# A fused token, attention and LoRA layer: opening, joint and end reordered, one tile of taps less made in transposed form

**Profile.** The page is one execution under the profiler, slowest core; times in us unless marked ns, Lnnn a source line. Parts: engine busy times, 40 slices in busy tenths (PEclk is TensorE's granted clock), DMA queues, the critical chain, the costliest instruction groups (busy, mean ns, idle before and its releaser), DMA issues.

```text
span 660.5 us, 8346 instructions
## 1 busy us (share of the span) xinstructions
PE 583.8 (88%) x3182; PEld 500.4 (76%) x3182; DVE 399.4 (60%) x652; ACT 299.5 (45%) x510; POOL 103.3 (16%) x167
## 2 busy tenths in 40 slices
PE   0596997799889899999989966869899999999995
PEld 0585885688778778888855855859788989998994
DVE  4566689699799897634454865324444644654512
ACT  0775336725825733435653945142353443443310
POOL 7882033015114112033100000000000000000000
PEclk9997999989989999999989987979999999999998
DMA  8640113222432535399315752733345344345211
GB/s 324 233 151 0 65 49 110 96 95 96 132 123 97 156 125 161 102 321 329 115 50 109 206 115 65 186 102 96 96 128 138 118 130 138 116 143 144 68 62 64
DMA packets 52661, 85.16 MB, mean 129 GB/s; under 512 B 5147, under 2 KB 38299, under 8 KB 52494
## 3 DMA queue, kind: packets, MB, share of 16 engines
q1 hardware_dynamic: 50414, 80.44, 39.8%
q10 hardware_dynamic: 2208, 4.19, 1.9%
HBM read 42.67 MB, written 31.47 MB: 112 GB/s over the span
## 4 chain that ended last, share of the span: by engine, by line
PE 45%; DVE 18%; ACT 13%; DMA 12%; SPq 6%; issue 3%; POOL 2%; DVEq 0%; ACTq 0%
PE acc L1261 11%; PE acc L1263 10%; PE acc L1262 10%; DMA h_t<-mid_x 7%; SPq L331 6%; ACT d_t L667 4%; PE side L1286 4%; ACT d_t L666 3%; DMA q_t<-d_t 3%; ACT d_t L674 2%; PE tp L1238 2%; DVE dT L931 2%; DMA out_dram<-h_t 1%; PE side L1377 1%; DVE rtmp L1002 1%
## 5 line engine op out<-in xcount | busy, mean ns | idle before, releaser
L1261 PE MATMUL acc<-w_hi,d_hi 128*128 128x512 f32 (+2 forms) x640 | 249.8, 390 | 20.5 <-DVE d_lo L908 7.1
L1263 PE MATMUL acc<-w_hi,d_lo 128*128 128x512 f32 (+2 forms) x640 | 240.3, 375 | 0.0
L1262 PE MATMUL acc<-w_lo,d_hi 128*128 128x512 f32 (+2 forms) x640 | 239.9, 375 | 0.0
L1261 PEld LDWEIGHTS acc<-w_hi,d_hi 128*128 128x128 f32 x640 | 124.2, 194 | 42.2 <-issue 12.9
L1263 PEld LDWEIGHTS acc<-w_hi,d_lo 128*128 128x128 f32 x640 | 123.3, 193 | 21.3
L1262 PEld LDWEIGHTS acc<-w_lo,d_hi 128*128 128x128 f32 x640 | 124.1, 194 | 11.1
L666 ACT ACTIVATE d_t<-h_t 128x1024 f32<-128x1024 f32 x40 | 42.4, 1060 | 109.8 <-DMA h_t<-mid_x 103.4
L931 DVE STREAM_TRANSPOSE dT<-q_t 128x1024 f32<-128x1024 f32 x20 | 45.4, 2272 | 71.2 <-DMA q_t<-d_t 71.2
L714 ACT ACTIVATE kst<-side 128x512 f32<-128x512 f32 x32 | 18.8, 598 | 70.2 <-PE side L1286 70.1
L576 POOL TENSOR_TENSOR ltmp<-c_im,lead 128x1024 f32<-128x1024 f32 x12 | 23.8, 1987 | 166.9 <-DVE left L1026 166.9
L667 ACT ACTIVATE d_t<-h_t,sc 128x1024 f32<-128x1024 f32 x40 | 46.1, 1152 | 1.3
(11 more groups left out here) (183 smaller groups left out, 798.0 us busy)
## 6 DMA issues: line engine op xcount, KB each, us to landing
q_t<-d_t SPq DMA_DIRECT2D x80, 128.0 KB, 3.4
out_dram<-h_t SPq DMA_DIRECT2D x19, 512.0 KB, 2.7
taps<-kst SPq DMA_DIRECT2D x16, 512.0 KB, 3.4
h_t<-taps SPq DMA_DIRECT2D x16, 512.0 KB, 3.4
mid_x<-h_t SPq DMA_DIRECT2D x16, 512.0 KB, 2.8
h_t<-mid_x SPq DMA_DIRECT2D x16, 512.0 KB, 4.0
m_nat<-in_L_attn_mask_dram SPq DMA_DIRECT2D x8, 512.0 KB, 6.7
w_nat<-in_L_attn_weight_dram SPq DMA_DIRECT2D x8, 512.0 KB, 5.4
```

The source lines that it names most:

```text
L1261: mm(dst, l_hi, r_hi, start=start, stop=False)
L1262: mm(dst, l_hi, r_lo, start=False, stop=False)
L1263: return mm(dst, l_lo, r_hi, start=False, stop=stop)
```

**Old kernel.**

| | before |
|---|---|
| median time | 658.04 us |
| profiled execution, its own time | 662.49 us |
| its span | 660.5 us |
| mean granted TensorE clock | 0.965 |
| PE busy | 583.8 us (88%) |
| VectorE busy | 399.4 us (60%) |
| ScalarE busy | 299.5 us (45%) |
| GpSimd busy | 103.3 us (16%) |
| DMA, mean | 129 GB/s |

**Reference program.**

```python
dt = exp(log_dt);  A = -exp(inv_A_real) + 1j * A_imag;  dtA = A * dt[:, None]
Cc = B * C * (exp(dtA) - 1.0) / A                      # C comes from x
K = 2.0 * einsum('chn,hnl->chl', Cc, exp(dtA[:, :, None] * arange(1024))).real
h = concatenate([K, txt], axis=1)                      # (16, 160, 1024) float32
w_masked = weight * (block_sums(mask, 32, 32) > 0)
h = h + layernorm(h) @ w_masked.T
n = layernorm(h)
A_eff = einsum('bn,nri->bri', gate, lora_A);  B_eff = einsum('bn,nor->bor', gate, lora_B)
h = h + n @ kernel + bias + (n @ A_eff.T) @ B_eff.T + (n @ lora_A_shared.T) @ lora_B_shared.T
```

**Patch.** In the opening, the mask loads go one ahead and the load of x goes last; both polynomial exponentials move from GpSimd to VectorE, one before the first mask sum and one after it; ScalarE centres the first two weight tiles before it waits for the turns that GpSimd works out; the statistics of tiles 0 and 1 go behind the weights. PE's order of block sums, weight tiles and mode transposes changes with it. In the taps, only tile 4 (tap tile 0) is made in transposed form; tile 5 is transposed from the rows read back from memory. At the joint, `d_t` becomes two buffers, and statistics write to a buffer that the hops do not read; half of the split of the stage-two weight goes into the iteration before; the last rows of stage one are added before the rest of that split; hops, loads of rows and loads of `up_w` are issued in another order. At the end, the low part of the last tile's low-rank rows is taken together with that of the tile before it. Smaller buffers for the LoRA transposes are laid out anew.

```diff
...
@@ -150,8 +151,10 @@
         as_raw = place("as_raw", [P, D], F32, X0 + 2 * KB)
         bs_nat = after("bs_nat", [P, OPB, RANK], F32)
         bs_dup = after("bs_dup", [P, OPB, 3, RANK], F32)
-        d_t = place("d_t", [P, D], F32, X0 + 10 * KB)
-        assert at["end"] <= X0 + 14 * KB
+        assert at["end"] <= X0 + 10 * KB
+
+        d_t = [place(f"d_t{i}", [P, D], F32, o) for i, o in enumerate((X0 + 10 * KB, X0 + 2 * KB))]
+        spare = place("spare", [P, D], F32, X0 + 6 * KB)
...
@@ -237,12 +240,14 @@
         TAPS = {3: (0, 1), 4: (2,), 5: (3,), 6: (4,), 7: (5, 6), 8: (7,), 9: (8,), 10: (9, 10), 11: (11,),
                 12: (12,), 13: (13,), 14: (14,), 15: (15,)}
-        DIRECT = (0, 1)
+        DIRECT = (0,)
         UNITS = ["w0", "w1", "w2", "w3", "t0", "t1", "w4", "w5", "w6", "w7"] + [f"t{t}" for t in range(2, T1)]
         NALT = 10
         W2_ORDER = (4, 5, 6, 7, 0, 1, 2, 3)
+        NEARLY = 4
+
         def unit(kind, i):
             return UNITS.index(f"{kind}{i}")
...
@@ -264,6 +269,10 @@
         TWO, LONE = (1, 2, 0, 1), (3, 0, 3, 0)
+
+        def low_tiles(g):
+
+            return {T1: (), TILES - 1: (g - 1, g), TILES: ()}.get(g, (g - 1,))
         def down_col(n):
...
@@ -325,11 +334,13 @@
             def hop(t):
                 sp.wait_ge(d_ok, t - T1 + 1)
+                if t == T1 + 1:
+                    sp.wait_ge(up_out[0], 64)
                 if t >= T1 + 2:
                     sp.wait_ge(tr_ok, t - T1 - 1)
                 for i in range(4):
                     sp.dma_start(q_t[t % 2][32 * i:32 * (i + 1), :, :].rearrange("p q k -> p (q k)"),
-                                 d_t[:, 2 * P * i:2 * P * (i + 1)]).then_inc(q_in[t % 2], 16)
+                                 d_t[t % 2][:, 2 * P * i:2 * P * (i + 1)]).then_inc(q_in[t % 2], 16)
             def store_last(t):
...
@@ -362,11 +373,12 @@
             load_m(3)
             load_w(3)
             nat1(1)
+            load_m(4)
             for i in range(4, KC):
-                load_m(i)
+                if i + 1 < KC:
+                    load_m(i + 1)
                 load_w(i)
-                if i == 5:
-                    sp.dma_start(x_nat[:, :, :, :], x.rearrange("c h n z -> h c n z")).then_inc(x_in, 16)
+            sp.dma_start(x_nat[:, :, :, :], x.rearrange("c h n z -> h c n z")).then_inc(x_in, 16)
             nat1(2)
             nat1(3)
...
@@ -419,40 +432,33 @@
                 sp.dma_start(up_w[3 * RANK:KX, batches, :].bitcast(F32),
                              bias_d.unsqueeze(1).to_broadcast([2, 2, D])).then_inc(up_in[s], 16)
-            for g in range(T1, TILES + 1):
+
+            nat2(T1 + 3)
+            sp.wait_ge(gemm_ok, T1)
+            for i in range(2):
+                sp.wait_ge(up_out[i], 64)
+            sp.wait_ge(bi_out, 32)
+            up_load(0)
+            store_mid(T1 - 1)
+            hop(T1 + 2)
+            up_load(1)
+            nat2(T1 + 4)
+            hop(T1 + 3)
+            up_load(2)
+            hop(T1 + 4)
+            store_out(T1)
+            up_load(3)
+            for g in range(T1 + 2, TILES + 1):
                 if g + 3 < TILES:
                     nat2(g + 3)
-                if g == T1:
-                    sp.wait_ge(gemm_ok, T1)
-                    for i in range(2):
-                        sp.wait_ge(up_out[i], 64)
-                    sp.wait_ge(bi_out, 32)
-                    up_load(0)
-                    up_load(1)
-                    store_mid(g - 1)
-                    hop(g + 2)
-                elif g == TILES:
+                if g == TILES:
                     store_last(g - 1)
                 else:
...
@@ -527,16 +528,7 @@
             then(G.tensor_tensor(A(14), A(8), A(8), ALU.mult))
             then(G.tensor_tensor(A(15), A(0), A(0), ALU.mult))
             G.tensor_tensor(A(14), A(14), A(15), ALU.add).then_inc(den_ok, 1)
-            then(G.tensor_scalar(A(9), A(8), dt, -1.0, ALU.mult, ALU.mult))
-            exp_parts(G, then, fused, A(9), N, A(5), A(6), A(7), pint[:, 0:N])
-            tk = pint[:, 0:N].bitcast(F32)
-            then(G.tensor_tensor(A(11), A(7), tk, ALU.mult))
-            fused(A(11), tk, -1.0, A(11), ALU.add, ALU.add)
-
-            pool.wait_ge(k_ev, 1)
...
@@ -560,6 +552,9 @@
             then(G.tensor_tensor(A(18), b_im, A(15), ALU.mult))
             then(G.tensor_tensor(modes_in[:, 5, 0, :], A(17), A(18), ALU.add))
             G.tensor_copy(modes_in[:, 4:6, 1, :], modes_in[:, 4:6, 0, :]).then_inc(m45_ok, 1)
+            pool.wait_ge(k_ev, 1)
+            pool.wait_ge(etab_ok, 1)
+            raw_turns(0)
             pool.wait_ge(x_in, 16)
...
@@ -659,19 +652,24 @@
             def stats(t):
                 f = t % 8
                 act.wait_ge(h_in[t % NH], in_count(t))
-                if T1 - 2 <= t < T1:
-                    act.wait_ge(q_in[t % 2], 64)
-                if t > T1:
-                    act.wait_ge(q_in[(t - 1) % 2], 64 * ((t - 1 - T1) // 2 + 1))
-                then(S.activation(d_t[:, :], h_t[t % NH][:, :], ACT.Copy, scale=-1.0 / D, accum_out=sc[:, f, 0:1]))
-                then(S.activation(d_t[:, :], h_t[t % NH][:, :], ACT.Square, bias=sc[:, f, 0:1], accum_out=sc[:, f, 1:2]))
+                rest = d_t[0] if t < T1 + 2 else spare
+                if t == T1 - 1:
+                    act.wait_ge(q_in[0], 64)
+                if t == T1 + 2:
+                    act.wait_ge(up_out[1], 64)
+                then(S.activation(rest[:, :], h_t[t % NH][:, :], ACT.Copy, scale=-1.0 / D, accum_out=sc[:, f, 0:1]))
+                then(S.activation(rest[:, :], h_t[t % NH][:, :], ACT.Square, bias=sc[:, f, 0:1], accum_out=sc[:, f, 1:2]))
                 S.activation(sc[:, f, 2:3], sc[:, f, 1:2], ACT.Sqrt, bias=half_pi[:, 2:3], scale=1.0 / D)\
                  .then_inc(st_ok[t // T1], 1)
             def normal(t):
                 f = t % 8
                 act.wait_ge(rs_ok[1], t - T1 + 1)
-                S.activation(d_t[:, :], h_t[t % NH][:, :], ACT.Identity, bias=sc[:, f, 6:7], scale=sc[:, f, 5:6])\
+                if t == T1 + 1:
+                    act.wait_ge(up_out[1], 64)
+                if t >= T1 + 2:
+                    act.wait_ge(q_in[t % 2], 64 * ((t - 2 - T1) // 2 + 1))
+                S.activation(d_t[t % 2][:, :], h_t[t % NH][:, :], ACT.Identity, bias=sc[:, f, 6:7], scale=sc[:, f, 5:6])\
                  .then_inc(d_ok, 1)
...
             act.wait_ge(turn1_ok, 1)
             S.activation(par[:, 2, 0:N], par[:, 4, 0:N], ACT.Sin, scale=TWO_PI)
             S.activation(par[:, 3, 0:N], par[:, 4, 0:N], ACT.Sin, scale=TWO_PI / 2).then_inc(sin1_ok, 1)
-            center(0)
-            center(1)
             hi_weight(0)
             center(2)
             hi_weight(1)
-            stats(0)
             center(3)
             hi_weight(2)
-            modes_out(0, 4, 0, 1)
+            modes_out(0, 4, 0)
             center(4)
             hi_weight(3)
             hi_tile1(0)
-            stats(1)
+            center(5)
             hi_tile1(1)
-            center(5)
+            center(6)
             hi_weight(4)
-            center(6)
+            center(7)
             hi_weight(5)
-            center(7)
+            modes_out(4, 2, 1)
             hi_weight(6)
             hi_weight(7)
-            modes_out(4, 2, 1, 0)
-            waves(0, second=False)
+            stats(0)
+            stats(1)
+            waves(0)
             hi_tile1(2)
-            waves(0, first=False)
             def low_rank_loads():
...
@@ -790,9 +787,23 @@
                 k, half = n // 2, n % 2
                 if k >= 2 and half == 0:
                     act.wait_ge(up_out[k % 2], 32 * (k // 2))
+                if n == 0:
+                    act.wait_ge(bt_ps, OPB)
                 act.wait_ge(bg_ps, n + 1)
                 S.activation(bq_hi[k % 2][0:NB * R8, half * HALF:(half + 1) * HALF], side[n % 2][0:NB * R8, :], ACT.Copy)\
                  .then_inc(bqhi_ok, 1)
+
+            def weight_hi(n):
+                j = W2_ORDER[n]
+                if n == 0:
+                    act.wait_ge(w2_in, 64)
+                    act.wait_ge(fd_ev, 2 * KC)
+                    act.wait_ge(bi_out, 32)
+                if n == NEARLY:
+                    act.wait_ge(bg_ps, 2 * NQR)
+                if j == 0:
+                    act.wait_ge(up_out[0], 64)
+                S.activation(w2_hi[:, j, :], w2_raw[:, j, :], ACT.Copy).then_inc(w2_hi_ok, 1)
             for g in range(2, T1):
...
@@ -823,27 +836,25 @@
                 if g == T1 - 2:
                     for n in range(4, 2 * NQR):
                         up_hi(n)
+                        if n < 4 + NEARLY:
+                            weight_hi(n - 4)
                 for q in TAPS.get(g, ())[1:]:
                     taps_out(q)
-                if g < T1 - 1:
+                if g < T1 - 2:
                     stats(g)
+                if g == T1 - 2:
+                    stats(T1 - 1)
```

(181 more changed lines are left out.)

27 lines of the change are left out of this document (5 added, 22 removed).

**Effect.** The edit saved 4.0% of the run time.

| | before | after |
|---|---|---|
| median time | 660.12 us (657.05 to 663.14, 4 runs) | 633.66 us (631.60 to 635.86, 4 runs) |
| ratio, 95% interval | | 0.960, 0.9537 to 0.9663 |
| profiled execution, its own time | 662.49 us | 631.60 us |
| its span | 660.5 us | 629.8 us |
| PE busy | 583.8 us (88%) | 573.1 us (91%) |

The changed kernel is faster by 26.5 us in the medians and by 30.7 us in the two profiled spans: the changed kernel's profiled execution is the fastest of its four, and the other kernel's, at 662.49 us, is slower than its median.

A forecast was written before the change was run, and what follows sets the result against it. The prediction held the kernel bound by PE wherever the product runs undisturbed, with gains only where PE idles: 8 + 4 + 10 + 2 = 24 us, cut to 20 us for overlap, giving 638 us, between 628 and 649 us.

The forecast's parts named there:

- the opening: Start of the kernel: PE's 10.4 us wait for the first centred weight tile, behind ScalarE's sine, shrinks; 8 us won.
- the joint: Passage from stage one to stage two: two buffers, early half split and new issue order return about 10 of 16 us.
- the end: Last part of the kernel: a gain of 2 us at most.
- the first taps: Tile 5 loses its direct form and the work order changes; the 3.8 us stall should mostly go; 4 us won.
- overlap: Whole kernel: gains overlap with the next limit (VectorE, DMA), so the sum of 24 us becomes a forecast of 20 us.
- The trip through memory: Tile 5's evictions, store and load take about 9 of 16 us before it is wanted, so mostly hidden.
- The stall in the first taps: PE's 3.8 us wait in the first taps, which should mostly go with the changed work order.
- The way to a slower kernel: Strongest case against: mask chain delayed, tile 5 late, early splits holding up gating; about 666 us; slower given 0.03.
- The delay of VectorE's mask chain: Opening: exponentials moved to VectorE delay its mask chain by 6 us.
- The wait of 7 us at tile 5: First taps: tile 5 arrives late by 7 us because everything before it has moved forward.
- early weight splits eat the joint's gain: Joint: early weight splits hold up the gating in VectorE's order and eat the joint's gain.

**Why the prediction was right in its sum and not in each step.**

The forecast was 638 us with a range of 628 to 649; the kernel took 633.66 us against 660.12. The prediction summed 8 us for the opening, 4 for the first taps, 10 for the joint (from tile 17 of stage one to tile 24 of stage two) and 2 for the end, and took 4 off for overlap. The profiled spans show 10.5, 0, 15.8 and 3.6 us, and 0.9 in between: 30.7 us, 26.5 us in the medians. Some of the nearness is luck: the 4 us of the first taps did not come, the 4 us taken off were not needed, and these two errors cancel; what puts the gain above the 20 us forecast are the opening, the joint and the end.

**The main cause** is that PE stands less at the joint. From tile 17 to tile 24 it took 123.7 instead of 139.5 us for the same matmuls: 8.2 us less idle (15.0 instead of 23.3) and 7.6 us less busy time at a granted clock of 0.97 instead of 0.91. These two profiles are the extremes. Over three profiles with the old code there and four with the new, the means are 138.7 and 125.4 us, 7.7 us of it idle time and 5.6 us busy time. The sum counted idle time alone, 10 us, and was near in it; what it left out is that PE also runs slower after a wait. No single edit does it. Two more buffers alone, in the kernel before, left the time at a ratio of 0.9993. In the changed kernel one buffer again cost 4.6 us of median, the whole weight split late brought a wait of 4.0 us at the first stage-two product, and the old order in which SyncE issues its transfers lengthened the stretch to 128.3 us, against 123.7 to 127.2 with the changed code. These prices are small and the intervals of the three ratios overlap that of the changed kernel.

What moved most is the first hop. The one that follows the last rows of stage one was issued 17.0 us after the first stage-two product before (390.5 and 373.5 us) and 6.5 us after it now (366.3 and 359.9 us). Before, VectorE added those rows at 388.8 us and ScalarE normalised the hop's own rows at 388.9 us, both behind the whole weight split; now they do so at 360.1 and 365.1 us, ahead of the end of the split. That this is the largest part is read from the traces; that order was not run alone, so which edit makes the joint's gain is not shown beyond this. The largest wait that is left, 8.6 us for low-rank rows at 412.2 us, stands behind ScalarE, which waits 15.1 us, until 406.6 us, for rows whose load SyncE issues at 402.7 us.

**The opening's size was near, its mechanism not.** The prediction said that ScalarE centres too late, behind a sine. Centring first, alone, in the kernel before brought 3.5 us at tile 0, because the first high parts still stood behind the sines, which waited for GpSimd. The exponentials moved to VectorE, alone, brought 6.4 us; and once they are moved, centring late again costs nothing (633.83 us). (Against a second profile of the old opening, 69.9 instead of 71.7 us, the two gains are 1.7 and 4.6 us.) What held up the opening was GpSimd's chain: its last step of the turns starts at 12.3 instead of 18.4 us. The prediction held these exponentials for a cost on VectorE. They are one, and the move still wins: the first mask sum is later by 1.2 us and the first masked weight tile by 3.7 us (13.05 instead of 9.36 us), and PE waits 12.6 instead of 8.9 us for the mask sums. The other 4.1 us of 10.5 come from the rest of the reordering. With the exponentials alone moved, the last weight tile is transposed 0.2 us behind the changed kernel, but PE then waits 5.3 us for its low part, as before the change, because VectorE has the scales of two tiles and a set of turns in front of it (it takes it at 51.8 us); in the changed kernel it takes it at 47.9 us and the wait is gone.

**The trip through memory was hidden, as said.** The rows of tile 5 are made by PE from 95.2 to 97.3 us and are transposed at 107.3 us, 10.0 us later where the prediction had about 9, and PE does not wait for them there. With the direct form put back the kernel took 634.92 us, and the wait ahead of the tile's product was 6.6 instead of 6.3 us. Leaving out the transposed form of one tile, which the title names, does nothing to the time that can be measured.

**The stall in the first taps was not won.** The prediction counted 4 us for it. Before, PE stood 3.8 us ahead of the product of tap tile 2 and 3.7 us ahead of tile 5; now it stands 1.3 and 6.3 us, the same within 0.2 us. Tile 5's split stands on ScalarE behind 9 us of waves. With the split moved ahead of them that wait fell to 1.3 us, and waits of 2.5 and 5.0 us came behind it; the kernel took 636.98 us. By these traces the stage is bound by the chain through the waves, so moving a wait in it wins nothing.

**The end** gave 3.6 instead of 2 us: the wait of 1.9 us for the last low-rank rows is gone, and PE was busy 1.7 us less for the same 100 matmuls at a granted clock of 1.00 instead of 0.88.

**The way to a slower kernel**, at about 666 us, had three parts. The delay of VectorE's mask chain came, at 3.7 us instead of 6, and was more than paid for by the earlier turns. The wait of 7 us at tile 5 came, at 6.3 us, but from ScalarE's waves and not from the trip through memory, and it took the place of other waits. That early weight splits eat the joint's gain did not come: with the splits late again the kernel was no faster (635.64 us).

**What to carry to other kernels.**

When a wait is to be removed, follow the in-order queue of each engine past it: a second buffer freed ScalarE and left VectorE waiting for the same transfer (ratio 0.9993), and only beside the new order of adding, splitting and issuing was it worth some microseconds. A chain of small dependent operations on GpSimd that ends in another engine's queue is worth more than its share of busy time tells: GpSimd was busy 16% of the span, and moving two exponentials off it brought tile 0 forward by 6.4 us. Where PE idles, look at how long its matmuls take behind the wait too: at the joint 7.7 us less idle time came with 5.6 us less busy time, in the means of several profiles. Before one pair of profiles is read, see how far kernels with the same code in that stretch lie apart, here by 2.4 to 3.5 us.

**What the runs showed of the hardware.**

The clock follows the waits at the joint. In the changed kernel, two neighbouring stretches (length, busy times, granted clock, DMA share, GB/s), the second with the wait of 8.65 us in it:

```profile
390.00:405.00 15.00, 13.57 (x84) 12.22 (x82) 5.29 (x7) 1.45 (x3) 0.00 (x0) 1.00 0.55 140
405.00:420.00 15.00, 7.78 (x40) 7.01 (x41) 5.31 (x11) 7.22 (x14) 0.00 (x0) 0.77 0.43 125
```

A mean of 0.77 is a part of the stretch at half the full clock, 1.2 of 2.4 GHz, after PE stood. PE starts again at 412.2 us; the granted clock is 0.50 from 412 to 414 us, 0.74 to 416 and 1.00 from there on, and a 128x512 matmul takes 0.63 us at 413.5 us and 0.39 us at 415.7 us. The Trainium skill, "TensorE: Matmul & The Clock Gate", "What's actually happening", has the array at 1.2 GHz when idle and at 2.4 GHz after sustained work; by that rule, these rows agree.

In the opening the row of the granted clock is not to be trusted. In the kernel before it reads 1.00 from 0 to 50 us, although PE is busy only 1.2 of the first 20 us, and eight transposes there take nearly twice as long as eight of the same shape later:

```profile
20.49 1.97 PE L1238 MATMUL tp<-ident,w_nat 128*128 128x128 f32 x8 [10.36 <-ACT w_nat L627]
...
84.02 1.03 PE L1238 MATMUL tp<-ident,h_t 128*128 128x128 f32 x8
```

In the changed kernel eight such transposes take 1.94 us at 28.97 us, where the granted clock reads 0.50. So a mean clock with the opening in it (0.95 and 0.89 for the first stretch, 0.965 and 0.967 for the spans) says nothing about which opening ran faster.

The same polynomial costs much less on VectorE: a multiply-add of 128x65 takes one instruction and 0.26 us there (six in 1.53 us), and on GpSimd two instructions, 0.39 and 0.30 us long, that started 0.86 us apart from pair to pair (7.66 and 8.52 us before). The first exponential took 9.3 us on GpSimd (3.80 to 13.1) and 3.2 us on VectorE (3.72 to 6.95).

A VectorE product of two SBUF operands takes longer beside a GpSimd product. In the changed kernel:

```profile
95.06 1.21 DVE L1039 TENSOR_TENSOR right<-wave 128x1024 f32<-128x1024 f32 x1
...
95.28 2.81 POOL L571 TENSOR_TENSOR ltmp<-c_im,lead 128x1024 f32<-128x1024 f32 x1 [4.16 <-DVE left L1063]
96.19 2.97 DVE L1039 TENSOR_TENSOR rtmp<-wave 128x1024 f32<-128x1024 f32 x1
```

The third, of the same form as the first, takes 2.97 instead of 1.21 us and ends 1.1 us after GpSimd's. The Trainium skill, "SBUF — State Buffer", "SBUF: two separate sides", has a port pair that a VectorE operation with two SBUF inputs and a GpSimd operation take in turn, each for its whole length; these rows agree with it. No run took the overlap away.
